# A two-layer attention CIN on one core: layer 0's k sum in column tiles, earlier ScalarE copies, the last product's input loaded by field, another GpSimd order in the first tiles

### What does this kernel compute?

```python
x0_wk = inputs * wk                      # (B, 40, K)
x0_wv = inputs * wv
xi_wq = res * wq                         # res: 40 fields in layer 0, 200 in layer 1
phi = jnp.einsum('bfk,bgk->bkfg', x0_wk, xi_wq)
alpha = jax.nn.softmax(phi, axis=2)      # over f
x = alpha * jnp.transpose(x0_wv, (0, 2, 1))[:, :, :, None]
x = x.reshape(Bb, Kk, -1)
out = jnp.einsum('bkc,cj->bjk', x, cw[0])   # 200 columns j
# res = out for the next layer; at the end:
cat.sum(axis=-1)                         # both layers' out, summed over k: (512, 400)
```

### What was edited?

- Layer 0's k sum was one matmul of `o0` (128 rows, 200 columns) with the whole 128 x 128 matrix of ones into `psM`, right after the second chunk of a tile, and ScalarE copied four rows of it. Now it is four matmuls with 32 columns of weights and 50 columns of data each, one for each group of 32 columns of the array, into 50 columns of the bank of layer 1's sums (`psS`), right before these sums. VectorE copies them, and four transfers store them. `psM`'s semaphore then counts five steps a tile instead of six.
- ScalarE copies the first transposes after exp chunk 4 instead of 5, the third before chunk 6 instead of after it, and the fourth after chunk 7 instead of before it.
- All quarters of `z` are loaded in the five pieces, and TensorE waits for each piece where it needs it.
- In the tiles before tile 0, GpSimd makes `args0(t + 5)` before `weight0(t + 4)`, and ScalarE's layer 0 exp comes at the start of the first half.

```diff
-MISC = 6
+MISC = 5
+JK = J // 4
...
             def store_ks(T):
-                sp.wait_ge(misc_used, MISC * (T + 1))
-                sp.dma_start(out[bass.ds(T * BT, BT), 0:J], ks[:]).then_inc(ks_stored, 16)
+                sp.wait_ge(ks_copied, T + 1)
+                for j in range(4):
+                    sp.dma_start(out[bass.ds(T * BT, BT), JK * j:JK * (j + 1)], ks[32 * j:32 * j + BT]).then_inc(ks_stored, 16)
...
-            def load_z(n):
-                for b in range(BT):
-                    sp.dma_start(zb[32 * b:32 * (b + 1), n % 2].rearrange("p (f g) -> p f g", f=F),
-                                 z_dram[32 * n:32 * (n + 1), 0:F, b]).then_inc(z_loaded[n % 2], 16)
-                    sp.dma_start(arg0[32 * b:32 * (b + 1), n % 2].rearrange("p (f g) -> p f g", f=FB),
-                                 z_dram[32 * n:32 * (n + 1), F:F + FB, b]).then_inc(z_loaded[n % 2], 16)
-
-            def load_first(k):
+            def load_z(n, k):
                 lo, hi = Z_PIECES[k]
                 for b in range(BT):
                     rows = slice(32 * b, 32 * (b + 1))
-                    dst = zb[rows, 0, lo * G:hi * G] if lo < F else arg0[rows, 0]
-                    sp.dma_start(dst.rearrange("p (f g) -> p f g", g=G), z_dram[0:32, lo:hi, b]).then_inc(z_piece[k], 16)
+                    dst = zb[rows, n % 2, lo * G:hi * G] if lo < F else arg0[rows, n % 2]
+                    sp.dma_start(dst.rearrange("p (f g) -> p f g", g=G), z_dram[32 * n:32 * (n + 1), lo:hi, b]).then_inc(z_piece[n % 2][k], 16)
...
-                load_z(n)
+                for k in (0, 1, 2, 3, 4):
+                    load_z(n, k)
...
-            def l0_ksum(T):
-                pe.wait_ge(misc_used, MISC * T + 5)
-                nc.tensor.matmul(psM[:, 1, 0:J], ones_k[:], o0[:], start=True, stop=True).then_inc(misc_done, 1)
+            def l0_ksum(T, t):
+                pe.wait_ge(misc_used, MISC * (T + 1))
+                if pos(T):
+                    pe.wait_ge(ks_copied, T)
+                if pos(t):
+                    pe.wait_ge(part_step, 4 * t)
+                for j in range(4):
+                    mm = nc.tensor.matmul(psS[32 * j:32 * j + 32, G:G + JK], ones_k[:, 0:32], o0[:, JK * j:JK * (j + 1)],
+                                          start=True, stop=True, skip_group_check=True)
+                mm.then_inc(ks_done, 1)
...
-                if n == 0 and r % 4 == 0:
-                    pe.wait_ge(z_piece[r // 4], 16 * BT)
+                if r % 4 == 0:
+                    pe.wait_ge(z_piece[n % 2][r // 4], 16 * BT * (n // 2 + 1))
...
-                    chunks(0, 1)
-                    if h == 0 and live(t + 2):
-                        l0_ksum(t + 2)
-                    chunks(2)
+                    chunks(0, 1, 2)
...
                     else:
+                        if live(t + 2):
+                            l0_ksum(t + 2, t)
                         if live(t):
                             sums(t, 0, (e + 3) % 4)
...
             for n in range(1, B // P):
-                pe.wait_ge(z_loaded[n % 2], 32 * BT * ((n - 1) // 2 + 1))
...
-                    if h == 1 and live(t + 4):
+                    if h == (0 if starts(t) else 1) and live(t + 4):
                         exp0(t + 4, s)
                     chunks(0, 1, 2)
                     if h == 0:
                         if live(t + 2):
-                            ks_copy(t + 2)
                             q_cast(t + 2, s, 0)
-                        chunks(3, 4, 5)
+                        chunks(3, 4)
                         if live(T):
                             chunk_copy(T, 0)
                             chunk_copy(T, 1)
-                        chunks(6)
+                        chunks(5)
                         if live(T):
                             chunk_copy(T, 2)
+                        chunks(6, 7)
+                        if live(T):
                             chunk_copy(T, 3)
-                        chunks(7)
...
+                if starts(t) and live(t + 5):
+                    args0(t + 5, 1 - s)
                 if live(t + 4):
                     weight0(t + 4, s)
                 if s == 0 and live(t + 4):
                     a_rows(t + 4, 1)
-                if live(t + 5):
+                if live(t + 5) and not starts(t):
                     args0(t + 5, 1 - s)
...
+            def ks_copy(T):
+                dve.wait_ge(ks_done, T + 1)
+                if pos(T):
+                    dve.wait_ge(ks_stored, 64 * T)
+                v.tensor_copy(ks[:], psS[:, G:G + JK]).then_inc(ks_copied, 1)
...
                 if r:
                     reciprocal(t - 1)
+                if live(t + 1):
+                    ks_copy(t + 1)
```

More of the change, by code:

```diff
@@ L45, in ends, with starts @@
     return isinstance(t, int) and t == TILES
+def starts(t):
+    return isinstance(t, int) and t < 0
 def pos(n):
@@ L97, in cin_kernel @@
         zS = sb("zS", [P, 2, 2 * G])
-        ks = sb("ks", [BT, J])
+        ks = sb("ks", [P, JK])
         s0 = sb("s0", [P, 2, 3, F])
@@ L168, in cin_kernel @@
         q_casts = sem("q_casts")
+        ks_done = sem("ks_done")
+        ks_copied = sem("ks_copied")
         ks_stored = sem("ks_stored")
-        z_loaded = [sem(f"z_loaded{n}") for n in range(2)]
-        z_piece = [sem(f"z_piece{k}") for k in range(len(Z_PIECES))]
+        z_piece = [[sem(f"z_piece{n}_{k}") for k in range(len(Z_PIECES))] for n in range(2)]
         z_added = sem("z_added")
@@ L274, in body @@
                     read_q(t + 1, 1 - s)
-                if live(t + 2):
-                    store_ks(t + 2)
+                if live(t + 1):
+                    store_ks(t + 1)
                 if live(t - 2):
@@ L314, in between @@
                         sp.wait_ge(z_stored[s], 16 * Z_DMAS * (TILES // 2 - 2))
-                    load_first(0)
-                    load_first(1)
+                    load_z(0, 0)
+                    load_z(0, 1)
                     sp.wait_ge(v_built, TILES)
@@ L322, in between @@
                     for k in range(2, len(Z_PIECES)):
-                        load_first(k)
+                        load_z(0, k)
             tiles_of(sp, body, between)
-            sp.wait_ge(ks_stored, 16 * TILES)
+            sp.wait_ge(ks_stored, 64 * TILES)
             for n in range(1, B // P):
@@ L411, in l0_transpose @@
                         pe.wait_ge(q_steps, Q_STEPS * (T - 1) + 1)
-                if pos(MISC * T + j - 1):
-                    pe.wait_ge(misc_used, MISC * T + j - 1)
+                if pos(MISC * T + (0, 0, 1, 2)[j]):
+                    pe.wait_ge(misc_used, MISC * T + (0, 0, 1, 2)[j])
                 lo, hi, bank = ROUNDS[j]
@@ L594, in out_copy @@
                 act.wait_ge(misc_done, MISC * T + 5)
+                if pos(T):
+                    act.wait_ge(ks_done, T)
                 nc.scalar.copy(o0[:], psM[:, 0, 0:J]).then_inc(misc_used, 1)
[L597 to L601, removed]
             def q_cast(T, s, step):
@@ L887, in add_z @@
             def add_z(n):
[L888 to L892, removed]
+                for k in range(3, len(Z_PIECES)):
+                    dve.wait_ge(z_piece[n % 2][k], 16 * BT * (n // 2 + 1))
                 x = zb[:, n % 2, 4 * FB * G:F * G]
```

### What did one profiled run look like?

How to read it: one execution, slowest core, us unless ns; L and a number is a source line. 1 busy time by engine, 2 the same in 40 slices (tenths; PEclk the granted TensorE clock), 3 DMA queues, 4 the chain that set the end, 5 groups by cost and what they waited for, 6 DMA issues and landing times.

```text
span 2763.4 us, 103507 instructions
## 1 busy us (share of the span) xinstructions
PE 2684.7 (97%) x34688; PEld 2207.6 (80%) x34688; DVE 2040.9 (74%) x2441; ACT 1780.0 (64%) x4225; POOL 2103.2 (76%) x1737
## 2 busy tenths in 40 slices
PE   4999999999999999999999999999999999999879
PEld 3788888888888888888888888888888888888579
DVE  3687777787777777787877787778777787877610
ACT  3666666666667666666666666667666666666422
POOL 7978788878888888878787888888888878786000
PEclk8999999999999999999999999999999999999989
DMA  3322222222222222222222222222222222223394
GB/s 131 108 58 50 62 48 63 49 58 53 57 55 55 55 57 55 55 56 53 60 48 63 49 60 50 57 55 55 55 57 55 55 56 54 58 49 100 91 196 78
DMA packets 417246, 178.17 MB, mean 64 GB/s; under 512 B 338992, under 2 KB 416304, under 8 KB 416432
## 3 DMA queue, kind: packets, MB, share of 16 engines
q1 hardware_dynamic: 417200, 177.54, 28.0%
HBM read 96.59 MB, written 80.77 MB: 64 GB/s over the span
## 4 chain that ended last, share of the span: by engine, by line
PE 95%; DVE 2%; POOL 1%; SPq 1%; issue 1%; DMA 1%; ACT 0%; POOLq 0%; DVEq 0%
PE psM L425 21%; PE psS L371 17%; PE psA L355 17%; PE psZ L398 12%; PE psB L383 10%; PE psM L417 8%; PE psZ L403 3%; PE psA L444 3%; PE psM L431 2%; PE psM L459 1%; DVE E L845 1%; DMA arg<-z_dram 1%; POOL arg L733 0%; SPq L293 0%; POOL arg L705 0%
## 5 line engine op out<-in xcount | busy, mean ns | idle before, releaser
L580 ACT ACTIVATE E<-psA 128x400 f32<-128x400 f32 x2560 | 1166.6, 510 | 766.6 <-PE psA L355 764.8
L845 DVE TENSOR_TENSOR E<-E,psB 128x2000 f32<-128x2000 f32 x512 | 1138.9, 2224 | 315.8 <-PE psB L383 304.7
L425 PE MATMUL psM<-cw_sb,y0T 124*128 124x200 f32 (+1 forms) x3328 | 740.8, 343 | 0.0
L355 PE MATMUL psA<-q_st,a_diag 128*128 128x200 bf16 x5120 | 708.1, 251 | 3.2 <-ACT E L580 3.0
L355 PEld LDWEIGHTS psA<-q_st,a_diag 128*128 128x128 bf16 x5120 | 494.9, 119 | 106.9 <-issue 40.9
L425 PEld LDWEIGHTS psM<-cw_sb,y0T 124*128 124x128 f32 (+1 forms) x3328 | 532.4, 191 | 17.2 <-ACT y0T L591 0.3
L371 PE MATMUL psS<-E,ones_f 128*32 128x200 f32 x10240 | 488.5, 335 | 0.8 <-ACT E L580 0.8
L735 POOL TENSOR_TENSOR arg<-arg,s 128x1600 f32<-128x1600 f32 x128 | 465.6, 3637 | 10.0
L733 POOL TENSOR_TENSOR arg<-arg,rec 128x1600 f32<-128x1600 f32 x128 | 368.9, 2882 | 105.5 <-DVE rec L810 105.5
L371 PEld LDWEIGHTS psS<-E,ones_f 128*32 128x32 f32 x10240 | 305.5, 109 | 121.2 <-ACT E L580 1.3
L398 PE MATMUL psZ<-E,v_st 128*32 128x200 f32 x8192 | 393.3, 332 | 0.0
(11 more groups left out here) (47 smaller groups left out, 2228.9 us busy)
## 6 DMA issues: line engine op xcount, KB each, us to landing
q_st<-q_parts SPq DMA_DIRECT2D x256, 200.0 KB, 3.6
a_diag<-a_parts SPq DMA_DIRECT2D x2048, 3.8 KB
q_parts<-q_out SPq DMA_DIRECT2D x128, 250.0 KB, 2.0
q_parts<-q_out SPq DMA_DIRECT2D x128, 100.0 KB, 2.0
z_dram<-zS SPq DMA_DIRECT2D x512, 25.0 KB, 2.0
E<-z_dram SPq DMA_DIRECT2D x12, 1000.0 KB, 13.8
z_dram<-zS SPq DMA_DIRECT2D x512, 12.5 KB, 1.4
q_parts<-q_out SPq DMA_DIRECT2D x128, 50.0 KB, 1.8
```

Of the source, the lines that this page charges most:

```text
L355: mm = nc.tensor.matmul(psA[:, bank, j * G:(j + 1) * G], a_diag[:, s, u, :, fa], q_st[:, s, u, :], start=True, stop=True)
L425: mm = nc.tensor.matmul(psM[:, 0, 0:J], y0T[0:n, c, :], cw0_sb[0:n, c, :], start=i == 0, stop=i == NCH0 - 1)
L580: nc.scalar.activation(E[:, e, c // 2, (c % 2) * 2 * G:(c % 2 + 1) * 2 * G], psA[:, ARG_BANK[c], 0:2 * G], ACT.Exp).then_inc(exp_done, 1)
L845: v.tensor_tensor(x, x, psB[:, 0:2 * G].unsqueeze(1).to_broadcast((P, FA, 2 * G)), ALU.mult).then_inc(norm_done, 1)
```

### How long did it take before?

| | |
|---|---|
| median of 3 runs | 2764.55 us (2763.01 to 2765.64) |
| the profiled execution's own time | 2765.25 us |
| its span | 2763.4 us |
| TensorE (PE) busy | 2684.7 us, 97% |
| TensorE weight load (PEld) busy | 2207.6 us, 80% |
| VectorE (DVE) busy | 2040.9 us, 74% |
| ScalarE (ACT) busy | 1780.0 us, 64% |
| GpSimd (POOL) busy | 2103.2 us, 76% |
| share of the chain that ended last | PE 95%, DVE 2%, POOL 1%, DMA 1% |

### What was expected?

The prediction took TensorE to bound the kernel, busy nearly all the time from tile 0 on. Savings of 23 us (k sum), 25 (ScalarE's order), 15 (end) and 8 (start) sum to 71 us, giving 2694 us, range 2666 to 2728.

### Did it help?

Faster: a run takes 1.8% less time than it did.

The changed kernel took 2714.36 us (median of 4 runs, 2713.61 to 2715.65) against 2765.01 us: the ratio is 0.982, with a 95% interval of 0.980 to 0.984, or 51 us less. Its profiled span is 2712.0 us.

A forecast was written before the change was run, and what follows sets the result against it.

The forecast's parts named there:

- The term for ScalarE's order: Chunk matmuls ahead of the third and fourth transpose rounds: copies some 0.4 us sooner save 0.2 us a tile, 25 us.
- The term for the k sum: Layer 0's k sum in each tile: four small matmuls take 0.25 us instead of 0.44 us, saving 23 us in all.
- The term for the end: TensorE's 14.27 us standstill for z's second quarter: loading in pieces removes the gap and a little more, 15 us.
- The term for the start: Tiles before tile 0: GpSimd's four waits of about 4 us go, one more argument pair costs 5.8 us; saves 8 us.
- The other side: Column tiles' weight loads don't overlap, ScalarE's order gives nothing: 2797 us; chance 0.02 for slower by over 0.2%.

### Why the prediction's range held although two of its four terms had the wrong sign

**The main cause.** The gain comes from ScalarE's order. With ScalarE's copies and exps reordered alone, the kernel took 2716.7 us against 2764.4 us: 48 us of the 51 us. TensorE had stood ahead of the third and fourth transpose round in each tile until ScalarE had copied the rounds before, 0.39 us a tile, and the profile booked this as busy matmul time: only the weight load shows it, with 50.3 us of idle time for ScalarE's copies, 253 times, where 2.9 us in 7 times are left after the change.

**The term for ScalarE's order: right mechanism, too small.** The prediction took 0.2 us a tile, 25 us, for earlier copies. The order alone measured 48 us. The prediction saw the two stretched pairs of chunk matmuls (0.29 and 0.33 us instead of 0.17 us, together 0.28 us) and took only most of that as won; the whole of it went, and another 0.11 us in the two transpose rounds themselves, as the distance from the first of these pairs to the product shows: 1.33 us before, 0.94 us with the new order.

**The term for the k sum: wrong sign.** The prediction said that replacing the matmul of 0.44 us by four column tiles of 0.25 us saves 23 us. The column tiles were cheaper than that, 0.11 us, but the change of the k sum alone made the kernel 10 us slower (2774.8 us against 2764.4 us). The step that failed is that work taken out of a TensorE that is busy all the time comes off the total, and with it the premise that ScalarE has slack: it is busy for only 64% of the time, but one of its exps is waited for. The k sum stood between two uses of one PSUM bank: chunk 9, its exp, chunk 2, a round trip of 0.99 us. Without it TensorE waits for the exp, and the stretch from chunk 9 to the sums is 1.29 us with the k sum and without it. The 0.11 us at the new place are then a plain cost. That this wait was a matter of order alone was shown by issuing chunk 9 before 0.7 us of the product instead of behind it, and its exp before ScalarE's copy of the product, in the changed kernel: the wait of 42.4 us fell to 3.5 us and the kernel took 2652.2 us, 62 us less. The same edit in the kernel before made it slower, 2787.0 us, since its k sum had its own round trip, over the copy of the product that it reads, at the same spot: the weight load of the k sum waited 39.8 us for that copy, against 4.0 us before the edit. So moving the k sum was what makes the gain possible, and the change as it stands doesn't collect it.

**The term for the end: right.** The prediction gave 15 us for the second quarter of `z` in pieces: the wait of 14.27 us for its load and a little of the slow restart. With the whole load put back into the changed kernel it took 15.8 us more, an idle stretch of TensorE of 14.3 us again in it. The restart adds a little: in the kernel before the granted clock was 0.56 in 14.3 us of the idle stretch and 0.51 in the 4.6 us behind it, which is the lower of its two levels, 1.2 GHz. The first eight transposes took 2.07 us there against 1.04 us after the change, and with the eight products behind them it was 4.6 us against 2.7 us to the next round. "TensorE: Matmul & The Clock Gate" of the Trainium skill says in "What's actually happening" that the throttled state is the default and activity releases it. By that rule the trace agrees: the low clock stands in and behind the idle stretch.

**The term for the start: wrong sign.** The prediction gave 8 us for GpSimd's order in the first tiles. With the old order put back into the changed kernel it took 2709.1 us, 5.3 us less; 3.8 us of them lie ahead of tile 0's first sums. Two steps failed. It counted four waits of about 4 us for the reciprocal, where the waits are 8.3 us in all (3.39, 3.25, 0.92 and 0.77 us): two of the four were already mostly filled with other operations, and the one that was read, from 27.22 to 31.15 us, held two small operations too. (By its own figures, 16 us less 5.8 us, the term would have been 10 us and not 8.) And it took the hidden wait for a gain without asking what ScalarE does in the meantime: ahead of TensorE's first full tile GpSimd's later operations then waited 4.0 and 3.8 us for ScalarE's casts (the second was 0.9 us before), beside the 5.8 us of one more pair of operations that had been counted.

**The sum.** The four terms measured +10.4 (k sum), -47.7 (ScalarE), -15.8 (end) and +5.3 us (start), together -47.8 us; the change measured -50.7 us. Each term has an uncertainty of some 4 us, so the 3 us between them say nothing. The predicted 2694 us were 20 us too low: the k sum and the start were 33 and 13 us worse than predicted, ScalarE's order 23 us better. The range held because these errors cancel in part, which is luck: the main gain was taken at about half its size, and two of the gains are losses.

**The other side.** The prediction's way to a slower kernel was that the weight loads of the column tiles don't overlap, 0.87 us a tile instead of 0.44 us. That did not come true: each lasts 109 ns, but eight of them with their matmuls pass in 0.11 us. "TensorE: Matmul & The Clock Gate" of the Trainium skill says in "The mechanism" that tiles at different positions in the array run at once; for the matmuls the trace agrees. The list there of what overlaps has a weight load overlap matmuls in flight only where the row group differs. Here the four tiles differ in columns alone, a matmul lasts 232 ns, and the loads follow each other more closely than one of them lasts, so they overlap, and the measurement decides.

**Why the k sum's place is tied.** "PSUM — Partial Sum Buffer" of the Trainium skill says in "The four PSUM rules" that the first matmul of a group clears the written bits of the whole bank in the partitions' quadrants that it writes. By that, a k sum that starts its own group in the bank of layer 1's sums, as this one does, can't stand at its old place, where a sums group is open; no run here tried it.

### What carries over to other kernels?

An engine that shows 97% busy can still be held by round trips, here for 0.39 us a tile, since the matmuls are shown as busy over short waits: compare start-to-start distances with those of the same instructions in an undisturbed stretch, and read the weight load's idle time. Before you take work out of such an engine, look at which buffer's two uses it stands between; if the round trip is as long as the work in between, the work is filler, and first the producer has to be issued earlier. When you reorder a helper engine to hide one wait, follow its in-order queue to the next: its other consumers get their data later.

### What did the runs show that was not expected?

- A matmul of 128 x 128 weights and 200 fp32 columns holds TensorE for 0.44 us between chunks; as four column tiles of 32 weights and 50 columns next to other column tiles it is 0.11 us.
- Two round trips of equal length can sit on one spot: 1.29 us from the same product step to the sums with the k sum, without it, and with chunk 9 moved out of it in the kernel before. Of the kernels run, only the one with both the k sum's move and the earlier chunk 9 shortens it, to a tile of 19.11 us against 19.91 us before the change (which includes the 0.39 us of ScalarE's order).
